# Self-attention of each pair of batches moved into the additive-attention loop, with softmax sums taken by two extra value columns

### What does this kernel compute?

```python
# x: (8, 64, 256); ctx: (8, 256, 256); all float32
def _L0_xattn_ref(features, masks, textual_features, q_masks, Ws, W, w, b, Wcw, bcw, Wcb, bcb):
    txt_proj = einsum('btd,de->bte', textual_features, Ws)
    feat_proj = einsum('bfd,de->bfe', features, W)
    h = tanh(txt_proj[:, None, :, :] + feat_proj[:, :, None, :] + b)     # (8, 64, 256, 256)
    rho = einsum('bftd,d->bft', h, w[:, 0]) + (1 - q_masks)[:, None, :] * NEG
    att = softmax(rho, axis=-1)
    txt_h = einsum('bft,btd->bfd', att, textual_features)
    w_s = tanh(einsum('bfd,od->bfo', txt_h, Wcw) + bcw)
    b_s = tanh(einsum('bfd,od->bfo', txt_h, Wcb) + bcb)
    return w_s * features + b_s

def _L0_attn_ref(x, W_qkv, b_qkv, W_out, b_out):         # 16 heads of 16
    q, k, v = split(x @ W_qkv.T + b_qkv, 3, axis=-1)
    attn = softmax(einsum('bhld,bhmd->bhlm', q * 16 ** -0.5, k), axis=-1)
    return einsum('bhlm,bhmd->bhld', attn, v) (heads joined) @ W_out.T + b_out

x = x + _L0_xattn_ref(_layernorm(x), ..., ctx, ...)      # additive attention
x = x + _L0_attn_ref(_layernorm(x), ...)                 # first self-attention
x = x + _L0_ffn_ref(_layernorm(x), ...)                  # mixture of experts
x = x + _L1_xattn_ref(ctx, _layernorm(x), ...)           # memory attention
x = x + _L1_attn_ref(_layernorm(x), ...)                 # retention
return x + _L1_ffn_ref(_layernorm(x), ...)               # mixture of experts
```

### What does the change do?

The self-attention of the first three pairs is cut into small pieces that stand between the steps of the next two pairs on every engine: pair p-1's gates, norm, projections and scores in the steps of pair p, and its softmax, values, output projection and residual in the steps of pair p+1. The last pair, and the rest of the one before, run after the 64th step, the last softmax in two halves. The row sums are no longer reduced and multiplied in by GpSimd: two columns of ones beside the values of each two heads (`VW = 34`) give them in the product with the values, which now has query rows on the partitions, and the division is one VectorE operation on the product. The value bias and the output bias are folded into one row. The eight PSUM banks become one tensor so that one instruction can read four of them, and the second text projection of a pair is read from SBUF by VectorE too. `summarize` moves to other steps, and the query scale into the exp. The diff, cut to its core:

```diff
+        assert at[0] <= txs_at
...
 
         arena_c = sb("arena_c", [P, 5120])
-        pr = arena_c[:, 0:4 * 512].rearrange("p (s n) -> p s n", s=4)
-        prT = arena_c[:, 4 * 512:6 * 512].rearrange("p (s n) -> p s n", s=2)
+        VW = 2 * HD + 2
+        vblk = arena_c[:, 3072:3072 + 2 * HH * VW].rearrange("p (b g w) -> p b g w", b=2, g=H // 2)
...
             shape[axis] = n
             return a.broadcast_to(shape)
...
+
+            def pair_rstd(q):
+
+                pool.wait_ge(sem("pair_var"), q + 2)
+                pool.tensor_tensor(rstd[:, q:q + 1], veps[:, q:q + 1], mhalf[:, 0:1], ALU.pow).then_inc(sem("pair_rstd"), 1)
+
+            def pair_bias(q):
+
+                pool.wait_ge(sem("gates_ready"), 3)
+                pool.wait_ge(sem("ln_ready"), NQ + q + 1)
+                pool.tensor_tensor(x[:, q, :], x[:, q, :], V("bo"), ALU.add).then_inc(sem("x_bias"), 1)
+                pool.wait_ge(sem("x_bias"), 2 * q + 1)
+                pool.wait_ge(sem("wbs_ready"), 2 * q + 2)
+                pool.tensor_tensor(x[:, q, :], x[:, q, :], wbs[:, 1, q:q + 1].broadcast_to([P, D]), ALU.add)\
+                    .then_inc(sem("x_bias"), 1)
+
+            def pair_masks(q):
+
+                pool.wait_ge(sem("qk_evac"), q + 1)
+                pool.tensor_tensor(kblk[:], bc(qk2[:, 2:4], 2, 2), bc(bc(hm2[:], 1, KT), 3, P), ALU.mult)\
+                    .then_inc(sem("pair_blk"), 1)
 
...
+                        pair_rstd(p - 1)
+                    if jj == 12:
+                        pair_bias(p - 1)
+                    if jj == 15:
+                        pair_masks(p - 1)
                 if n in PHASED:
                     q, k = 1 + PHASED.index(n) // KT, PHASED.index(n) % KT
                     pool.wait_ge(sem(f"ctxT_in{q}"), 32)
...
                 pool.dma_start(slot[s][:, 0:E0_N], e0_in[s]).then_inc(sem(f"slot{s}_in"), 16)
-            rsqrt(1, rstd[:], veps[:], NQ)
-
-            pool.wait_ge(sem("x1_ready"), NQ)
-            pool.memset(vblk[:], 0.0).then_inc(sem("vblk_zero"), 1)
-            for i in range(2 * NQ):
-                pool.wait_ge(sem("sc_inv"), i + 1)
-                v = pr[:, i % 4, :].rearrange("p (h m) -> p h m", h=HH)
-                pool.tensor_tensor(v, v, bc(hinv[:, i % 2, :], 2, S), ALU.mult).then_inc(sem("sc_norm"), 1)
+            pair_rstd(NQ - 1)
+            pair_bias(NQ - 1)
...
+            def pair_gates(q):
+
+                act.wait_ge(sem("rinv_ready"), q + 1)
+                act.wait_ge(sem("dots_ready"), 2 * q + 2)
+                for c, b_ in enumerate(("bcw", "bcb")):
+                    act.activation(wbs[:, c, q:q + 1], dots[:, q, c:c + 1], ACT.Tanh, bias=V(b_),
+                                   scale=rinv[:, q:q + 1]).then_inc(sem("wbs_ready"), 1)
+
+            def pair_exp(q, gs, n):
+
+                act.wait_ge(sem("sc_shift"), 2 * q + gs.stop // 2)
+                act.activation(pr2[:, gs], pr2[:, gs], ACT.Exp, scale=float(HD) ** -0.5).then_inc(sem("sc_exp"), n)
+
+            act.wait_ge(sem("v_in"), 16)
...
-                if n % PAIRS == 2 and n > PAIRS:
-                    exp_scores(n // PAIRS - 1)
+                if n > PAIRS:
+                    p, jj = n // PAIRS, n % PAIRS
+                    if jj == 1:
+                        exp_scores(p - 1)
+                    if jj == 4:
+                        pair_gates(p - 1)
+                    if jj == 0:
+                        pair_exp(p - 2, slice(0, 4), 2)
+                    if n == NQ * PAIRS - 2:
+                        pair_exp(p - 1, slice(0, 4), 2)
             exp_scores(NQ - 1)
...
+            act.wait_ge(sem("ws_used"), NQ)
+            act.activation(smT[:].rearrange("p k n -> p (k n)"), bank[2][:], ACT.Copy).then_inc(sem("memT_ready"), 1)
+            pair_gates(NQ - 1)
+            act.wait_ge(sem("qk_mm"), 1)
+            act.activation(qkT[:].rearrange("p k n -> p (k n)"), bank[3][:], ACT.Copy).then_inc(sem("memT_ready"), 1)
+
...
+            act.wait_ge(sem("qk_evac"), NQ)
+            act.activation(kblk[:, :, 1], qk2[:, 2:4], ACT.Copy, scale=hm2[:, 1:2]).then_inc(sem("blkA_ready"), 1)
+            act.wait_ge(sem("v_mm0"), NQ)
+            act.wait_ge(sem("pv_pair"), 2 * NQ - 3)
+            v_ps = bank[VB[NQ - 1]][:].rearrange("p (b g c e) -> p b g c e", b=2, g=HH, c=2)
+            for c in range(2):
+                r = slice(64 * c, 64 * c + 64)
+                act.activation(vheads[r, :, :, c, :], v_ps[r, :, :, c, :], ACT.Copy).then_inc(sem("vz_ready"), 1)
+            for gs in (slice(0, 2), slice(2, 4)):
+                pair_exp(NQ - 1, gs, 1)
+            act.wait_ge(sem("pr_tr"), 2 * NQ)
+            act.activation(prT2[:, 4:8].rearrange("p x t -> p (x t)"), bank[6][:], ACT.Copy).then_inc(sem("prTA_ready"), 1)
+            act.wait_ge(sem("qv_mm"), 2)
+            act.activation(qv[:].rearrange("p h d -> p (h d)"), bank[0][:], ACT.Copy).then_inc(sem("qv_ready"), 1)
 
...
             pe.wait_ge(sem("wz_ready"), 1)
+
+            qkv = V("qkv", KT, 3 * D)
+
+            def pair_rows(q):
+
+                pe.wait_ge(sem("ln_ready"), NQ + q + 1)
+                for kt in range(KT):
+                    ins = pe.transpose(bank[5][:, kt * P:(kt + 1) * P], ln[:, q, kt * P:(kt + 1) * P], ident)
+                ins.then_inc(sem("pairT_tr"), 1)
+
+            def pair_proj(q):
+
+                pe.wait_ge(sem("lnT_pair"), q + 1)
+                if q > 0 and q < NQ - 1:
+                    pe.wait_ge(sem("xr_ready"), q)
+                at_q = slice(q * P, (q + 1) * P)
+                for i in range(4):
+                    for kt in range(KT):
+                        ins = pe.matmul(bank[6][:, i * P:(i + 1) * P], qkv[:, kt, i * P:(i + 1) * P], lnT[:, kt, at_q],
+                                        start=(kt == 0), stop=(kt == KT - 1))
+                ins.then_inc(sem("qk_pair"), 1)
+                for b2 in range(2):
+                    b = 2 * q + b2
+                    for kt in range(KT):
+                        for c in range(2):
+                            ins = pe.matmul(bank[VB[q]][64 * c:64 * c + 64, b2 * D:(b2 + 1) * D],
+                                            lnT[:, kt, b * S:(b + 1) * S], qkv[:, kt, 2 * D:3 * D],
+                                            start=(kt == 0), stop=(kt == KT - 1))
+                ins.then_inc(sem("v_mm0"), 1)
+
+            def pair_scores(q):
+
+                pe.wait_ge(sem("qk_evac"), q + 1)
+                for b2 in range(2):
+                    for k in range(KT):
+                        for g in range(4):
+                            r = slice(32 * g, 32 * g + 32)
+                            ins = pe.matmul(bank[SC0[g]][64 * b2:64 * b2 + 64, k * P:(k + 1) * P],
+                                            qk2[r, k, b2 * S:(b2 + 1) * S], kblk[r, k, :, b2 * S:(b2 + 1) * S],
+                                            start=True, stop=True)
+                            if b2 == 1 and k == KT - 1:
+                                ins.then_inc(sem("sc_pair"), 1)
+
+            def pair_turn(q, halves):
+
+                for half in halves:
+                    pe.wait_ge(sem("sc_exp"), 2 * q + half + 1)
+                    for g in (2 * half, 2 * half + 1):
+                        for k in range(KT):
+                            ins = pe.transpose(bank[5 + half][:, (2 * (g % 2) + k) * P:(2 * (g % 2) + k + 1) * P],
+                                               pr2[:, g, k * P:(k + 1) * P], ident)
+                    ins.then_inc(sem("pr_tr"), 1)
+
+            def pair_values(q):
+
+                if q < NQ - 1:
+                    pe.wait_ge(sem("prT_ready"), q + 1)
+                else:
+                    pe.wait_ge(sem("vz_ready"), 2)
+                for gs in (((0, 1, 2, 3),) if q < NQ - 1 else ((0, 1), (2, 3))):
+                    if q == NQ - 1:
+                        if gs[0] == 0:
+                            pe.wait_ge(sem("prT_ready"), NQ)
+                        else:
+                            pe.wait_ge(sem("prTA_ready"), 1)
+                    for k in range(KT):
+                        for g in gs:
+                            for b2 in range(2):
+                                j = 4 * k + g
+                                ins = pe.matmul(bank[7][64 * b2:64 * b2 + 64, j * VW:(j + 1) * VW],
+                                                prT2[:, 2 * g + k, b2 * S:(b2 + 1) * S], vblk[:, b2, j, :],
+                                                start=True, stop=True)
+                ins.then_inc(sem("pv_pair"), 1)
+
+            def pair_back(q):
+
+                pe.wait_ge(sem("oT_pair"), 2 * q + 1)
+                for k in range(KT):
+                    ins = pe.transpose(bank[5][:, k * P:(k + 1) * P],
+                                       orow[:, 4 * k:4 * k + 4].rearrange("p g c e -> p (g c e)"), ident)
+                ins.then_inc(sem("pv_pair"), 1)
+
+            def pair_out(q):
+
```

(290 more changed lines are left out.)

323 lines of the change are left out of this document (88 added, 235 removed).

### Where does the old version spend its time?

The page is one execution under the profiler, slowest core; times in us unless marked ns, Lnnn a source line. Parts: engine busy times, 40 slices in busy tenths (PEclk is TensorE's granted clock), DMA queues, the critical chain, the costliest instruction groups (busy, mean ns, idle before and its releaser), DMA issues.

```text
span 610.9 us, 12892 instructions
## 1 busy us (share of the span) xinstructions
PE 510.3 (84%) x4990; PEld 396.7 (65%) x4990; DVE 341.4 (56%) x632; ACT 315.3 (52%) x327; POOL 253.2 (41%) x162
## 2 busy tenths in 40 slices
PE   6788858967987779797889999998297797999994
PEld 5354534534554335656779999997275686999993
DVE  3999679788976983667454334343855450111114
ACT  1999999999999999236221110101110332222230
POOL 2999678778875973304145000005111131000005
PEclk9799989998998999999959999999699678999998
DMA  8500100020007940790113347377400014555113
GB/s 308 230 2 2 58 13 1 2 69 2 1 1 256 369 135 1 316 407 3 70 53 132 144 189 271 154 291 253 155 1 3 0 54 158 222 183 188 45 35 103
DMA packets 25076, 74.56 MB, mean 122 GB/s; under 512 B 1984, under 2 KB 19904, under 8 KB 22208
## 3 DMA queue, kind: packets, MB, share of 16 engines
q0 software_dynamic: 3840, 44.13, 18.9%
q1 hardware_dynamic: 17440, 25.97, 12.3%
q10 hardware_dynamic: 3744, 3.74, 1.8%
HBM read 57.57 MB, written 16.25 MB: 121 GB/s over the span
## 4 chain that ended last, share of the span: by engine, by line
PE 48%; POOL 14%; DVE 13%; ACT 10%; issue 10%; DMA 4%; SPq 0%; DVEq 0%; POOLq 0%; ACTq 0%
PE bank L1066 10%; PE bank L1103 7%; PE bank L1082 6%; PE bank L1091 6%; POOL arena_a L397 5%; ACT arena_a L529 5%; PE bank L796 4%; POOL arena_s L397 4%; DVE arena_s L1324 3%; ACT arena_s L529 3%; PE bank L747 2%; PE bank L713 2%; PE bank L720 2%; PE bank L934 2%; DMA arena_b<-expert_out,rid 2%
## 5 line engine op out<-in xcount | busy, mean ns | idle before, releaser
L529 ACT ACTIVATE arena_s<-arena_s 128x4096 f32<-128x4096 f32 x32 | 114.2, 3611 | 0.0
L529 ACT ACTIVATE arena_a<-arena_a 128x4096 f32<-128x4096 f32 x31 | 110.4, 3610 | 0.0
L1324 DVE TENSOR_TENSOR arena_s<-bank,arena_c 128x2048 f32<-128x2048 f32 x64 | 91.5, 1484 | 20.7 <-PE bank L796 20.7
L1324 DVE TENSOR_TENSOR arena_a<-bank,arena_c 128x2048 f32<-128x2048 f32 x64 | 91.3, 1483 | 13.3 <-PE bank L796 13.2
L397 POOL TENSOR_TENSOR arena_s<-arena_b,arena_c 128x1536 f32<-128x1536 f32 x32 | 88.0, 2760 | 24.7 <-PE bank L796 24.6
L796 PE MATMUL bank<-arena_a,wz 128*32 128x256 f32 x1024 | 67.2, 410 | 35.7 <-ACT arena_a L529 22.0
L397 POOL TENSOR_TENSOR arena_a<-arena_b,arena_c 128x1536 f32<-128x1536 f32 x32 | 88.0, 2762 | 18.0 <-PE bank L796 16.3
L796 PEld LDWEIGHTS bank<-arena_a,wz 128*32 128x32 f32 x1024 | 34.2, 118 | 67.8 <-ACT arena_a L529 31.3
L1511 DVE COPY arena_c<-bank 128x256 f32<-128x256 f32 x26 | 11.0, 424 | 115.6 <-PE bank L1045 115.1
L796 PE MATMUL bank<-arena_s,wz 128*32 128x256 f32 x1024 | 60.8, 381 | 13.3 <-ACT arena_s L529 13.3
L373 POOL TENSOR_TENSOR token<-mhalf 128x1 f32<-128x1 f32 x14 | 2.6, 186 | 166.5 <-DVE arena_c L1525 121.3
(11 more groups left out here) (255 smaller groups left out, 822.5 us busy)
## 6 DMA issues: line engine op xcount, KB each, us to landing
arena_s<-e_in POOLq DMA_DIRECT2D x4, 2694.0 KB, 10.6
arena_a<-e_in POOLq DMA_DIRECT2D x4, 2694.0 KB, 16.2
arena_s<-e_in POOLq DMA_DIRECT2D x4, 2180.0 KB, 8.8
arena_a<-e_in POOLq DMA_DIRECT2D x4, 2180.0 KB, 8.7
expert_rows<-zeros SPq DMA_DIRECT2D x2, 2560.0 KB, 16.2
expert_out<-zeros SPq DMA_DIRECT2D x2, 2560.0 KB, 20.1
arena_c<-ws_in SPq DMA_DIRECT2D x4, 1024.0 KB, 5.6
expert_out<-arena_c ACTq DMA_DIRECT2D x24, 128.0 KB, 1.7
```

Of the source, the lines that this page charges most:

```text
L529: act.activation(hj, hj, ACT.Tanh).then_inc(sem("h_tanh"), 1)
L1324: ins = dve.tensor_tensor(h[:, b2, xs], bc(text, 1, nx), bc(features(p, jj, b2, xs, slice(0, KT)), 3, T), ALU.add)
```

### How fast was the old version?

| | before |
|---|---|
| median of 3 executions | 613.67 us (611.21 to 615.31) |
| the profiled execution, its own time | 612.75 us |
| span of its trace | 610.9 us |
| busy over the span: PE / DVE / ACT / POOL | 84% / 56% / 52% / 41% |
| mean granted TensorE clock | 0.937 of full speed |

### What happened to the run time?

Change in run time: +3.8%.

| | before | after |
|---|---|---|
| median | 613.58 us (611.21 to 615.31) | 636.19 us (635.44 to 637.43) |
| ratio, 95% interval | | 1.0383, 1.0345 to 1.0421 |
| span of the trace | 610.9 us | 634.9 us |
| first tanh begins | 17.5 us | 24.6 us |
| last tanh ends | 243.6 us | 297.4 us |

The change made the kernel 3.8% slower. All of it arises ahead of the routing: the first tanh 7.1 us later, the steps 46.7 us longer, the tail 29.9 us shorter, together 23.9 us.

The account below looks back on a forecast made before the run. The prediction took ScalarE to bound the 64 steps, with a self-attention tail after them. From 613.7 us it took 30 for the tail and added 5 of ScalarE work and 6 of hold-ups: about 594 us, range 583 to 604.

Parts of the forecast that it names:

- ScalarE sets the pace.: Inside the 64 steps: ScalarE is busy for all 58.0 us of the third pair, the other engines for less.
- About 5 us of ScalarE work and 6 us of hold-ups in the steps.: In the steps: three exps and six small tanhs add 5 us on ScalarE; pieces delaying the next tanh add 6 us.
- The hold-ups that I had named: In the steps: engines work in order with four buffers of lead, so some pieces delay the next tanh; 6 us allowed.
- About 30 us leave the tail.: Between last tanh and routing's transposes: 63 us shrink to a chain of about 25 short links, 31 to 34 us.
- The slower way that I gave a chance of 6%: VectorE and TensorE lose their lead over ScalarE; 48 later steps grow by 0.8 us each, giving 622 us; chance 0.06.

Follow-up runs that it names:

- both edits: The changed kernel with VectorE's eighth reading the first batch's text from PSUM and ScalarE's wait for `v_in` moved behind the 17th tanh: 595.5 us, ratio 0.9699.

### Why was the prediction wrong?

The change made the kernel slower by 3.8% (613.6 to 636.2 us); I had forecast 594 us. The main cause: one of VectorE's two additions in each step of the additive attention (128x512) reads the text from its SBUF copy in place of PSUM. GpSimd reads SBUF in the same step, and the addition then waits for it: 1.23 us in the mean in place of 0.68, 64 times, 35 us of VectorE's time. VectorE then sets the pace for most of the steps, and not ScalarE's tanh: in sixteen steps of the third and fourth pair, 71.6 us, VectorE was busy for 65.3 and ScalarE for 58.8. With that operand read from PSUM again, and nothing else undone, the steps were 24.6 us shorter (248.2 us in place of 272.8), and the routing began at 301.5 us, as in the kernel before (301.0), not at 324.9. With the addition given to GpSimd, the results unchanged, the kernel took 615.3 us. Of the 42 us between forecast and result, about 36 lie in the steps (46.7 us longer, where I had 11) and 7 at their start; the tail's saving came out as forecast, but by two errors that cancelled.

The Trainium skill states in "SBUF — State Buffer", section "Who interferes with whom", that a VectorE instruction with two SBUF inputs contends with a GpSimd instruction that reads SBUF, and in the section "Summary: rules for kernel authors" that the second of them to issue is blocked until the first is done. The traces agree in the step's addition: 0.67 us while GpSimd had nothing to do, 3.02 us for one that began 0.3 us into an addition of GpSimd and ended half a microsecond after it, and 0.70 to 0.77 us in the mean when GpSimd's additions were cut to 8 columns. One instruction was held for longer than that rule has it, which the last section shows.

Point by point:

- "ScalarE sets the pace." Right for the kernel before (58.0 of 58 us busy in the third pair) and wrong after: 58.8 of 71.6 in sixteen steps. This is the step that failed. I carried VectorE's own step work over as it was, 48.4 us for a pair, and added 9 us of pieces, 57 together; the sixteen steps had 65.3. The diff line that changes the operand of the step's addition was read as a change of place, at the old price.
- "About 5 us of ScalarE work and 6 us of hold-ups in the steps." The steps grew by 46.7 us. With GpSimd's additions cut to 8 of 256 text columns, they grew by 13.9 us (240.0 in place of 226.1). So the pieces themselves cost about what I had summed, and some 33 us come from VectorE's waits for GpSimd: 24.6 go with the steps' own addition, and about 8 more with pieces whose inputs lie in SBUF. That the 8 are these waits is a reading of the rows: a multiply-add of 256 columns took 0.48 us in the kernel before, when GpSimd was idle, 2.14 us in the mean between the steps after the change, 3.0 there with the addition out of PSUM, and 0.49 with GpSimd's additions cut.
- The hold-ups that I had named exist too. The exp of a pair is put behind the first tanh of a later pair, its shift on VectorE ahead of the fourth step's additions. ScalarE waited for it 20.3 us in three places after the change, 12.0 with the addition out of PSUM, 8.8 with GpSimd's additions cut. So a part of what the operand cost shows up in these waits: with the 17.6 us for the additions and 5.4 of added work of ScalarE they make 43.3 of the 46.7 us. The waits of the kernel after, from 24 to 300 us (who waited for whom, us in total, times, longest):

```profile
ACT arena_a L569 <- DVE arena_a L1410: 20.3, 3, 7.4
...
ACT arena_a L581 <- DVE arena_a L1502: 12.3, 8, 4.1
```

- "About 30 us leave the tail." Right: 57.4 us became 27.5, 29.9 us less. But the rows under it were misread. I took 236.6 us for the end of the last tanh, where the chain of waits merely leaves ScalarE; the last tanh begins at 240.0 and ends at 243.6. And the matmuls at 299.4 us on `zeros` only keep TensorE running; the routing's transposes begin at 301.0. The tail was 57.4 us, not 63, and the new one 27.5, not 31 to 34; the two errors cancelled.
- The start was not in the sum at all. ScalarE now waits for a load of constants ahead of the first tanh, which begins 7.1 us later. With that wait moved behind the 17th tanh, the kernel took 631.6 us, 4.6 us less.
- The slower way that I gave a chance of 6% (VectorE and TensorE lose their lead) named the right engine, but charged it to the pieces. The kernel before with the SBUF operand alone, and no piece, took 621.1 to 631.9 us, its steps 16.5 us longer: the operand does not need them. I was wrong there a second time, since I expected 0 to 8 us from it; the addition rose to 1.38 us, not to 1.0 to 1.3, and VectorE's 3.66 us a step passed the tanh's 3.61.
- Even without the operand the gain would not have been 20 us. With it out of PSUM, the start (8.4 us later) and the pieces (22.1 us, their waits for GpSimd among them) took back the whole tail of 30 us. With the addition out of PSUM and the constants awaited later, the routing would begin 4.5 to 9.5 us earlier than in the kernel before, an estimate from the times of that kernel's faster executions; in the one that was traced it began at 305.3 us, 4.3 us later.

Left open: how much of the last 13.9 us belongs to each piece was not tried. ScalarE's wait for the shifts (8.8 us) and its own added work, three exps of 1.06 us and six small tanhs of 0.37 (5.4 us together), add up to 14.2, which leaves little for anything else; this is a sum of rows, not a run. An exp put behind a later tanh, which might take most of its wait away, was not tried either.

### What carries over to other kernels?

When a diff moves an operand from PSUM to SBUF, price the instruction anew: look at whether its other input is in SBUF too, and what GpSimd does at that time. An engine with 10 us of slack in 58 can lose all of it to one operand: here the operand alone raised VectorE's two additions from 2.96 to 3.66 us a step. Read the waits that a change adds ahead of a loop as well as those in it, and take the end of an engine's work from that engine's own rows, not from the place where the chain of waits leaves it.

### What did the runs show of the hardware?

An instruction of VectorE that waits for GpSimd can lose more than one turn. In the profiled execution of the kernel with both edits, a product of 256 columns with both inputs in SBUF (0.42 us when GpSimd's additions were cut to 8 columns) took 13.72 us while GpSimd ran five additions on end, and finished after them (timeline, start us, us):

```profile
44.86 2.78 POOL L433 TENSOR_TENSOR arena_a<-arena_b,arena_c 128x1536 f32<-128x1536 f32 x1
45.06 13.72 DVE L1479 TENSOR_TENSOR arena_b<-c_sb,v_sb 128x256 f32<-128x256 f32 x1
47.57 5.50 POOL L433 TENSOR_TENSOR arena_s<-arena_b,arena_c 128x1536 f32<-128x1536 f32 x2
53.01 5.49 POOL L433 TENSOR_TENSOR arena_a<-arena_b,arena_c 128x1536 f32<-128x1536 f32 x2
58.70 5.67 DVE L1503 TENSOR_TENSOR arena_s<-banks,arena_c 128x2048 f32<-128x2048 f32 x4
```

It waited past four ends of GpSimd's instructions, not one. In the changed kernel the same instruction took 2.50 us. It is one case in one execution, which took 606.0 us where others of the same kernel took 592.1 to 597.1; that this instruction made the whole difference is not shown.
